# Two accumulating scatters in flight in the expert stage of a graph and mixture-of-experts layer

### Which function is being tuned?

```python
x = x + gnn(layernorm(x), adj, ...)            # 3327 x 256
x = x + moe(layernorm(x), ...)
# moe: 8 experts, the best 2 of each row
logits = xn @ Wr + br
top_vals, top_idx = top_k(logits, 2)
w = softmax(top_vals)
for e in range(8):
    h = gelu(xn @ W1[e] + b1[e])               # 256 -> 512
    y = y + (h @ W2[e] + b2[e]) * w_full[:, e] # 512 -> 256
```

### Which lines change?

A row occurs once among the rows of one expert, so blocks of the same expert never touch the same row of `out`. The change keeps two semaphores, for even and for odd blocks. A scatter waits for the scatter two blocks earlier (same semaphore) and, on the other semaphore, for as many blocks as the experts before its own have of that parity. This count, `done_i`, is worked out on VectorE in the routing stage and loaded into a register by GpSimd before each scatter. Padding lanes of odd and even blocks go to different spare rows, for which `out` grows by 128 rows.

```diff
--- before.py
+++ after.py
@@ -964,7 +964,8 @@
         tmp_b = sb2("tmp_b", [P, NBLK, E8])
         blk = sb2("blk", [P, 4, NBLK])
         valid = sb2("valid", [P, NBLK], I32)
-        ids = sb2("ids", [P, NBLK], I32)
+        ids = sb2("ids", [P, NBLK + NBLK % 2], I32)
+        done_i = sb2("done_i", [P, NBLK], I32)
         row_i = sb2("row_i", [P, NBLK], I32)
         exp_i = sb2("exp_i", [P, NBLK], I32)
         lane = sb2("lane", [P, 1])
@@ -1019,7 +1020,7 @@
                 pool.iota(step_b[:, :, :], [[1, NBLK], [0, E8]], base=0, channel_multiplier=0,
                           allow_small_or_imprecise_dtypes=True)
                 pool.iota(lane[:, :], [[0, 1]], base=0, channel_multiplier=1, allow_small_or_imprecise_dtypes=True)
-                pool.iota(ids[:, :], [[0, NBLK]], base=NP, channel_multiplier=1)
+                pool.iota(ids[:, :], [[0, (NBLK + 1) // 2], [P, 2]], base=NP, channel_multiplier=1)
                 pool.iota(xs[:, :, D:D + 1].bitcast(I32), [[P, T], [0, 1]], base=0, channel_multiplier=1).then_inc(f_k1, 1)
 
                 for c in range(2):
@@ -1146,6 +1147,12 @@
                 dve.tensor_scalar(exp_i[:, :], blk[:, 0, :], E8 - 1.0, None, ALU.min)
                 dve.tensor_copy(row_i[:, :], blk[:, 1, :])
                 dve.tensor_tensor(tail_i[:, :], held_n, region[:, 0, :], ALU.add).then_inc(f_tail, 1)
+                link(dve.tensor_tensor(tmp_b[:, :, :], past[:, :, :], by_block(blocks[:, 0:E8]), ALU.mult))
+                link(dve.tensor_reduce(blk[:, 2, :], tmp_b[:, :, :], AX.X, ALU.add))
+                dve.tensor_scalar(blk[:, 3, 0:NBLK:2], blk[:, 2, 0:NBLK:2], 0.5, -0.25, ALU.mult, ALU.add)
+                link(dve.tensor_scalar(blk[:, 3, 1:NBLK:2], blk[:, 2, 1:NBLK:2], 0.5, 0.25, ALU.mult, ALU.add))
+                link(dve.tensor_scalar(blk[:, 3, :], blk[:, 3, :], MAGIC, -MAGIC, ALU.add, ALU.add))
+                link(dve.tensor_scalar(done_i[:, :], blk[:, 3, :], float(P // 8), float(P // 8), ALU.mult, ALU.max))
                 link(dve.tensor_tensor(jump[:, 0:E8 - 1], held_n[:, 1:E8], held_n[:, 0:E8 - 1], ALU.subtract))
                 link(dve.tensor_scalar(jump[:, E8 - 1:E8], held_n[:, E8 - 1:E8], -1.0, None, ALU.mult))
                 link(dve.tensor_tensor(tmp_b[:, :, :], past[:, :, :], by_block(jump[:, 0:E8]), ALU.mult))
@@ -1203,7 +1210,8 @@
         ys = sb2("ys", [P, 2, D])
         wgt = sb2("wgt", [P, XBUF])
         g_in = [sem(f"g_in{k}") for k in range(XBUF)]
-        (x_tp, x_te, x_cp, up_ps, up_ev, h_tp, h_ev, dn_ps, yb_ok, y_ok, added) = (sem(f"g_{k}") for k in range(11))
+        (x_tp, x_te, x_cp, up_ps, up_ev, h_tp, h_ev, dn_ps, yb_ok, y_ok) = (sem(f"g_{k}") for k in range(10))
+        added = [sem(f"added{k}") for k in range(2)]
         psX, psH, psG, psY = banks[0], banks[1:3], banks[3:5], banks[5:7]
         with nc.Block() as block:
             @block.sync
@@ -1314,7 +1322,7 @@
                     dve.wait_ge(yb_ok, b + 1)
                     dve.wait_ge(x_cp, b + 1)
                     if b >= 2:
-                        dve.wait_ge(added, 16 * (b - 1))
+                        dve.wait_ge(added[b % 2], 16 * (b // 2))
                     dve.tensor_scalar(ys[:, b % 2, :], yb[:, :], wgt[:, b % XBUF:b % XBUF + 1], None,
                                       ALU.mult).then_inc(y_ok, 1)
                     if b + 1 < NBLK:
@@ -1333,16 +1341,21 @@
             @block.gpsimd
             def _(pool):
                 for b in range(NBLK):
+                    if b == 1:
+                        pool.wait_ge(added[0], 16)
+                    elif b >= 2:
+                        earlier = pool.value_load(done_i[0:1, b:b + 1], min_val=16, max_val=16 * NBLK)
+                        pool.wait_ge(added[b % 2], 16 * (b // 2))
+                        pool.wait_ge(added[1 - b % 2], earlier)
                     pool.wait_ge(y_ok, b + 1)
-                    if b >= 1:
-                        pool.wait_ge(added, 16 * b)
                     pool.indirect_dma_start(
                         out=out, out_offset=bass.IndirectOffsetOnAxis(ap=ids[:, b:b + 1], axis=0),
-                        in_=ys[:, b % 2, :], in_offset=None, compute_op=ALU.add).then_inc(added, 16)
-                pool.wait_ge(added, 16 * NBLK)
-
-
-_OUT = ((NP + P, D), "float32")
+                        in_=ys[:, b % 2, :], in_offset=None, compute_op=ALU.add).then_inc(added[b % 2], 16)
+                pool.wait_ge(added[0], 16 * ((NBLK + 1) // 2))
+                pool.wait_ge(added[1], 16 * (NBLK // 2))
+
+
+_OUT = ((NP + 2 * P, D), "float32")
 
 
 def kernel(**inputs):
```

### What did one profiled run look like?

How to read it: one execution, slowest core, us unless ns; L and a number is a source line. 1 busy time by engine, 2 the same in 40 slices (tenths; PEclk the granted TensorE clock), 3 DMA queues, 4 the chain that set the end, 5 groups by cost and what they waited for, 6 DMA issues and landing times. The chain is left out here.

```text
span 2546.5 us, 31625 instructions
## 1 busy us (share of the span) xinstructions
PE 2041.3 (80%) x9702; PEld 1564.3 (61%) x9702; DVE 1590.2 (62%) x4786; ACT 1075.1 (42%) x1493; POOL 812.0 (32%) x2288
## 2 busy tenths in 40 slices
PE   5899985999999998789999999999835113059995
PEld 4677764777777785567776677667625113036663
DVE  3655577566565542678877788878898756223332
ACT  4333322333333324777677767777742001012221
POOL 0000000000000001666677666776671000533333
PEclk9999997999999999899999999999967565579998
DMA  3111110111111113111111111211000082223332
GB/s 114 41 59 59 59 58 22 53 59 59 58 46 57 58 59 98 41 61 50 57 52 63 59 54 45 63 63 50 23 5 5 5 305 67 89 71 60 58 59 36
DMA packets 64358, 152.73 MB, mean 60 GB/s; under 512 B 7105, under 2 KB 48513, under 8 KB 63617
## 3 DMA queue, kind: packets, MB, share of 16 engines
q1 hardware_dynamic: 53136, 135.58, 16.6%
q0 software_dynamic: 10992, 14.61, 3.5%
HBM read 123.36 MB, written 26.81 MB: 59 GB/s over the span
## 5 line engine op out<-in xcount | busy, mean ns | idle before, releaser
L496 PE MATMUL bank<-Xf,adj 128*128 128x257 f32 x1352 | 350.9, 392 | 0.0
L496 PE MATMUL bank<-X,adj 128*128 128x257 f32 x1352 | 349.0, 387 | 0.0
L557 ACT COPY L<-bank 128x512 f32<-128x512 f32 (+1 forms) x416 | 190.8, 515 | 370.9 <-PE bank L513 370.7
L566 ACT ACTIVATE AT<-bank 128x512 f32<-128x512 f32 (+1 forms) x364 | 196.3, 571 | 325.7 <-PE bank L452 324.5
L464 PE MATMUL bank<-Xa,AT 128*128 128x256 f32 x1352 | 325.0, 383 | 3.7 <-ACT AT L566 3.7
L464 PE MATMUL bank<-X,AT 128*128 128x256 f32 x1352 | 323.0, 379 | 0.0
L496 PEld LDWEIGHTS bank<-Xf,adj 128*128 128x128 f32 x1352 | 250.3, 192 | 93.2 <-issue 59.5
L496 PEld LDWEIGHTS bank<-X,adj 128*128 128x128 f32 x1352 | 246.3, 189 | 90.2 <-issue 56.9
L340 POOL MEMSET st<- 128x1 f32 x52 | 5.1, 98 | 916.5 <-ACT E L588 891.9
L464 PEld LDWEIGHTS bank<-Xa,AT 128*128 128x128 f32 x1352 | 249.6, 193 | 34.2 <-ACT AT L566 4.9
L464 PEld LDWEIGHTS bank<-X,AT 128*128 128x128 f32 x1352 | 246.9, 190 | 29.5
(11 more groups left out here) (359 smaller groups left out, 3538.1 us busy)
## 6 DMA issues: line engine op xcount, KB each, us to landing
adj<-in_adjT SPq DMA_DIRECT2D x104, 832.0 KB, 4.6
xgs<-xg SPq DMA_DIRECT2D x59, 129.0 KB, 2.1
h_dram<-hb SPq DMA_DIRECT2D x52, 128.0 KB, 4.7
W1e<-in_W1e SPq DMA_DIRECT2D x1, 4096.0 KB, 22.0
W2e<-in_W2e SPq DMA_DIRECT2D x1, 4096.0 KB, 31.5
Xf<-in_x SPq DMA_DIRECT2D x1, 3328.0 KB, 12.5
hx<-h_dram SPq DMA_DIRECT2D x26, 128.0 KB, 4.5
xs<-h_dram SPq DMA_DIRECT2D x1, 3328.0 KB, 13.0
```

Of the source, the lines that this page charges most:

```text
L496: last = pe.matmul(psR[n % 2][:, 0:D + 1], adj[:, j // HALF, j % HALF, :], (X0 if n < T else Xf1)[:, j, :], start=(j == 0), stop=(j == T - 1))
L557: act.copy(L[:, :].rearrange("p (j s n) -> p j s n", s=2, n=P)[:, g0:g0 + n, side, :], psL[side][:, 0:n * P].rearrange("p (j n) -> p j n", ...
L566: act.activation(AT[:, n % NAT, 0:w, :], psT[n % 2][:, 0:w * P].rearrange("p (y n) -> p y n", y=w), ACT.Relu).then_inc(t_ev, 1)
```

### How long did it take before?

| what | value |
|---|---|
| time, median of 3 runs | 2551.7 us (2550.04 to 2553.15) |
| profiled execution: time, span | 2548.21 us, 2546.5 us |
| busy in the span: TensorE, VectorE, GpSimd | 2041.3, 1590.2, 812.0 us |
| share of the chain that ended last: DMA out<-ys,ids | 8% |
| scatters (line 1339): count, GpSimd busy | 59, 91.7 us |
| VectorE idle before line 1306, "issue" part (it loads a register there), 59 blocks | 26.1 us |
| VectorE idle before line 1159, last copy of the routing stage, released by DMA xg<-xs,slot | 26.6 us |

### What was expected?

Serial scatters, 4.55 us apart, were taken as the bound; at TensorE's 4.10 us the last starts at 2270.7 + 58 x 4.10 = 2508.5 us, 29.0 us earlier. Forecast 2522.5 us, range 2517 to 2533; faster: 0.91.

### Faster or slower?

New time over old: 0.988, so faster.

The kernel takes 2520.23 us (median of four runs, 2517.84 to 2520.82) against 2550.87 us before in the same measurement: a ratio of 0.988 (95% interval 0.9868 to 0.9892), 30.6 us less.

The account below looks back on a forecast made before the run.

Parts of the forecast that it names:

- the serial scatters: Expert stage: from 2299 us on scatters follow one another 4.55 us apart, 3.80 us to landing plus GpSimd's 0.75 us.
- a scatter that starts while its predecessor flies: Expert stage, same expert: a scatter waits only for the one two before, so TensorE sets the pace, 4.10 us.
- the sum: First to last scatter start: 2270.7 + 58 x 4.10 = 2508.5 us, 29.0 us earlier; the last two blocks may give 2 us.
- The ys on the chain of waits: Between two scatters: the chain shows ys weighted there, but by the counts it fills the buffer of the scatter after.
- The delays at the first block of an expert: There the old order holds; 4.55 against 4.10 delays one scatter by 0.45 us, the next is free, nothing adds up.
- The side costs: New VectorE work on the counts, before a copy waiting 26.6 us, costs nothing; the register load costs 0.44 us.
- The register load: On GpSimd, per scatter: 0.44 us, sized from VectorE's load as 26.1/59.
- GpSimd's need: Per scatter: 1.55 + 0.75 + 0.44 = 2.7 us, under TensorE's 4.10 us.
- The way to slower: Two accumulating scatters in flight hinder each other: a pair takes 9.6 us, not 9.1; 26 x 0.5 us, 2565 us; slower: 0.04.

### Why was the prediction right?

**What bounded the kernel before.** The prediction took the serial scatters as the bound of the expert stage, 3.80 us to land and 0.75 us until GpSimd starts the next, and TensorE as not binding. Right: with half of both matrix products left out the kernel before still took 2544.5 us, 0.18% less, and its scatters stayed 4.54 us apart. One reading was off: the prediction let this order begin at 2299 us. The second scatter already started 4.60 us behind the first (2270.74, 2275.34), and from the third on each start stands 0.75 us behind the landing ahead of it; until 2299 us only TensorE's products ran ahead at 4.10 us. The forecast counted all 58 intervals, so this cost it nothing.

**The main cause.** The change lets the scatters go at the 4.10 us per block that TensorE's products need, in place of 4.55 us or more in the serial order. That is the order of the scatters and not the rest of the change: with the wait for every earlier scatter put back, and the two semaphores, the counts, the register loads and the spare rows kept, the time was that of the kernel before (ratio 0.9995, 0.9985 to 1.0005). From first to last start the 59 scatters took 266.8 us before and 236.4 us after, 30.4 us less, and the medians differ by 30.6 us.

**What the change really hides.** The prediction spoke of a scatter that starts while its predecessor flies. In the kernel as it is this is the exception, 12 scatters of 59: landings take 3.8 us in the median and starts are 4.10 us apart. What has left the path is, first, GpSimd's way from a landing to the next start. With the order put back the chain shows it as 0.03 + 0.49 + 0.22 = 0.74 us; now the wait for ys is met, and that way is begun, before the scatter ahead has landed. Of the 0.75 us, 4.55 - 4.10 = 0.45 us are gained per block, up to TensorE's pace; some 0.3 us are slack.

Second, long landings have left it. 58 x 0.45 us is 26.1 of the 30.4 us. Another 2.9 us are what the kernel before took beyond 58 x 4.55: five of its landings took 4.10 to 5.11 us, and the scatters behind them started 4.86 to 5.86 us after the ones ahead. In the kernel after four landings took 4.26 to 5.24 us, and the next scatter started 3.75 to 4.10 us after each; here the flight of two together does count. The last 1.4 us come from the ends of the stage, as the sum shows.

**The ys on the chain of waits.** The prediction set aside the ys that the chain put between two scatters: by the counts of the semaphore it belongs to the scatter after. Right: with three buffers ys and the old order the kernel took the same time (ratio 0.9999).

**The sum.** 58 x 4.10 = 237.8 us were forecast between the first and the last start, and up to 2 us less because the last two blocks have no first product behind them. It is 236.4 us: the last three starts stand 3.88, 4.47 and 1.86 us apart, 2.1 us under three paces, and the first scatter, 0.27 us behind its ys and not 0.79, puts 0.5 us back. The forecast was 2522.5 us, which let those 2 us be taken back elsewhere; the median is 2520.2 us.

**The delays at the first block of an expert.** 0.45 us were forecast for one scatter, with nothing added up. Right: the scatter at 2307.32 us came 4.66 us after the one before it and the next 3.55 us after that, together two paces of 4.10; TensorE's products kept their 4.10 us. Apart from the third scatter and the last but one, seven are held up like this, each starting 0.74 us behind the landing ahead of it, and it is the same seven with half of the products left out. Eight experts make seven changes; the trace does not name the expert, so that these are the first blocks is inferred from the count.

**The side costs.** The VectorE work on the counts was to be hidden by the wait of 26.6 us for the row scatters. That wait measured 24.75 us after, 1.9 us less for some 2.1 us of new work, so the work is paid out of it. The register load was sized at 0.44 us, from idle time of VectorE ahead of its own load; on GpSimd's queue it shows as 0.22 us, inside the 0.74 us. GpSimd's need, put at 2.7 us for a scatter with everything added, was too high as well: with half of the products left out scatters started as little as 1.86 us apart. Both sizes were off, and without effect, as either stays under 4.10 us.

**The way to slower.** Two accumulating scatters in flight were to hinder each other. With half of TensorE's products left out the kernel after took 2453.9 us, its scatters started 2.97 us apart in the mean, and they still landed in 3.8 us in the median. So there is no such cost at that pace, and the same run shows that TensorE's work sets the time of the kernel after: less of it took some 65 us off. At the faster pace the two buffers ys and the landings bind again, at about 2.7 us per block inside an expert.

**The length of a landing.** The landing takes 3.80 us from GpSimd's start; GpSimd is busy for the first 1.55 us, and 2.25 us are left. By the trace's DMA packets the first row starts to move at 2.13 us, the last has moved at 3.44 us, and the landing comes some 0.35 us later. The Trainium skill ("DMA: Bandwidth & Descriptors", section on the anatomy of one DMA on the gpsimd path) gives a fixed cost of about 2.0 us, mostly the receipt of the write, and a small part by size, bytes / 436e3; for 128 rows of 1 KB that is an estimate of 2.0 + 0.3 = 2.3 us. The trace is near it, at 2.25 us, only if GpSimd's busy time is left out; counted from GpSimd's start it is 1.5 us more. Nor does the receipt make up most of it here: no more than some 0.35 us lie behind the last packet. The same page, in the section on why a DMA increments its semaphore by 16, warns that two DMAs in flight on one semaphore can satisfy a wait for the first before it has landed, and asks for one semaphore per slot in flight; the change does so, and no run here shows what one semaphore would do.

### What carries over to other kernels?

When a chain of DMAs is serial by a wait for the landing, its cycle is the landing plus the way from the semaphore to the next start; count that way in (0.75 of 4.55 us here), and the landings that take longer, and compare the cycle with the pace of the next engine, for the gain ends there. An order that the data needs only at some blocks can be kept at those alone: here seven delays of 0.3 to 0.6 us cost nothing, since each was made good at the next block. When the chain of waits names an instruction between two transfers, check by the semaphore counts whose data it is, before making it faster.

### What did the runs show of the hardware that was not expected?

Two accumulating indirect scatters of 128 rows, in flight together with starts 1.86 to 3.5 us apart, landed in 3.8 us in the median (3.5 to 5.4, half of TensorE's products left out), as serial ones did (3.6 to 5.1 in the kernel before). GpSimd's way from a met wait to the start of an indirect scatter was the same 0.74 to 0.79 us whether a landing (0.74 or 0.75) or a VectorE write (0.79) met it, and with or without a register load for the next block; only the very first scatter started 0.27 us behind its ys, in both kernels.
